# q and k of each head leave PSUM as one 128-row part, and DMAs place their rows

**Profiler page.** The page is one execution under the profiler, slowest core; times in us unless marked ns, Lnnn a source line. Parts: engine busy times, 40 slices in busy tenths (PEclk is TensorE's granted clock), DMA queues, the critical chain, the costliest instruction groups (busy, mean ns, idle before and its releaser), DMA issues.

```text
span 2968.2 us, 32664 instructions
## 1 busy us (share of the span) xinstructions
PE 2885.2 (97%) x12160; PEld 2342.1 (79%) x12160; DVE 2208.2 (74%) x3054; ACT 1736.3 (58%) x2171; POOL 410.4 (14%) x253
## 2 busy tenths in 40 slices
PE   5999999999999999999999999999999999999997
PEld 4887778887888878887788887888878888788886
DVE  5777777777777767777777777777777777777775
ACT  3777437764377643776447764477644775457653
POOL 2012010120111201111011110111110111101111
PEclk9999999999999999999999999999999999999999
DMA  8111211111121111211112121121201212112110
GB/s 300 60 47 51 71 50 58 47 51 71 50 68 40 49 70 50 75 33 56 63 50 75 40 75 36 61 68 40 79 35 54 68 40 79 43 47 76 29 40 29
DMA packets 88285, 179.96 MB, mean 61 GB/s; under 512 B 42560, under 2 KB 42816, under 8 KB 84672
## 3 DMA queue, kind: packets, MB, share of 16 engines
q1 hardware_dynamic: 88128, 177.88, 18.4%
HBM read 131.47 MB, written 28.02 MB: 54 GB/s over the span
## 4 chain that ended last, share of the span: by engine, by line
PE 88%; DVE 6%; issue 3%; ACT 2%; DMA 1%; POOL 0%; SPq 0%; POOLq 0%; DVEq 0%; ACTq 0%
PE ps_s L1187 9%; PE ps_s L1188 9%; PE ps_misc L1181 8%; PE ps_acc L1238 7%; PE ps_acc L1239 7%; PE ps_acc L1249 7%; PE ps_misc L1130 6%; PE ps_misc L1132 6%; PE ps_misc L1131 5%; PE ps_s L1131 4%; PE ps_s L1130 4%; PE ps_s L1132 4%; DVE el L912 3%; PE ps_misc L1383 2%; PE ps_misc L1384 2%
## 5 line engine op out<-in xcount | busy, mean ns | idle before, releaser
L622 ACT ACTIVATE eh<-ps_s 128x1024 fp32r<-128x1024 f32 (+1 forms) x640 | 601.3, 940 | 651.1 <-PE ps_s L1188 649.3
L865 DVE TENSOR_REDUCE mx_half<-ps_misc 128x1 f32<-128x512 f32 x960 | 653.2, 685 | 298.3 <-PE ps_misc L1181 290.5
L912 DVE TENSOR_TENSOR el<-ps_s,eh 128x1024 fp32r<-128x1024 f32 (+1 forms) x640 | 709.8, 1109 | 110.3 <-ACT ps_s L625 69.6
L625 ACT ACTIVATE ps_s<-ps_s 128x1024 f32<-128x1024 f32 (+1 forms) x640 | 597.5, 934 | 0.0
L1238 PE MATMUL ps_acc<-eh,vh 128*128 128x512 f32 x1024 | 404.7, 395 | 2.4 <-ACT hf L661 1.5
L1239 PE MATMUL ps_acc<-eh,vl 128*128 128x512 f32 x1024 | 403.5, 394 | 0.0
L1187 PE MATMUL ps_s<-q_hh,k_hl 128*128 128x512 f32 x896 | 360.6, 402 | 5.7 <-DVE el L912 2.5
L1188 PE MATMUL ps_s<-q_lm,k_h 65*128 65x512 f32 x896 | 355.6, 397 | 0.0
L1249 PE MATMUL ps_acc<-el,vh 128*128 128x512 f32 x1024 | 308.8, 392 | 0.1
L1181 PE MATMUL ps_misc<-k_hl,q_hh 128*128 128x512 f32 x704 | 286.5, 420 | 1.4 <-DVE mx_half L865 1.4
L1181 PEld LDWEIGHTS ps_misc<-k_hl,q_hh 128*128 128x128 f32 x704 | 213.2, 309 | 52.6 <-issue 21.9
(11 more groups left out here) (162 smaller groups left out, 4650.2 us busy)
## 6 DMA issues: line engine op xcount, KB each, us to landing
w_qk<-qk_hl SPq DMA_DIRECT2D x70, 512.0 KB, 3.6
w_v<-v_hl SPq DMA_DIRECT2D x22, 1024.0 KB, 6.8
x_in<-in_x SPq DMA_DIRECT2D x8, 2048.0 KB, 8.9
x_mid<-in_x SPq DMA_DIRECT2D x8, 2048.0 KB, 8.5
out<-x_mid SPq DMA_DIRECT2D x16, 1024.0 KB, 4.6
k_h<-k_hl SPq DMA_DIRECT2D x48, 256.0 KB, 3.0
x_r<-rden_row SPq DMA_DIRECT2D x32, 256.0 KB, 3.4
w_v<-v_hl SPq DMA_DIRECT2D x16, 512.0 KB, 5.5
```

Source lines behind the costliest of these rows:

```text
L622: nc.scalar.activation(eh[i % 2][:, 0:width], src, ACT.Exp, scale=scale).then_inc(e_hi, 1)
L865: drain(nc.vector.reduce_max(mx_half[h % 2][:, t, n : n + 1], misc(pair), AX_X), what)
L912: nc.vector.tensor_tensor(el[i % 2][:, 0:width], src, eh[i % 2][:, 0:width].bitcast(F32), ALU.subtract).then_inc(emptied, 1)
```

**Starting point.**

| what | value |
|---|---|
| time, median of 3 | 2969.67 us |
| the profiled execution's own time | 2970.17 us |
| its span | 2968.2 us |
| TensorE (PE) busy | 2885.2 us, 97% |
| VectorE (DVE) busy | 2208.2 us, 74% |
| ScalarE (ACT) busy | 1736.3 us, 58% |
| share of PE in the chain that ended last | 88% |
| mean granted clock of TensorE | 0.995 |
| copy of k's high rows to k_h1, issue to landing | 3.0 us (256 KB) |
| longest wait of PE, at the start (for VectorE's statistics) | 21.5 us |

**Task.**

```python
# layer 0, x: (8, 512, 32, 32), N = 1024, 8 heads of 64 channels
xn = group_norm(x, norm_w, norm_b)                 # 32 groups
qkv = einsum('bchw,oc->bohw', xn, qkv_w).reshape(B * 8, 3 * 64, N)
q, k, v = split(qkv, 3, axis=1)
attn = softmax(einsum('bct,bcs->bts', q * scale, k * scale), axis=-1)
h = einsum('bts,bcs->bct', attn, v).reshape(B, C, H, W)
x = einsum('bchw,oc->bohw', h, proj_w) + proj_b + x
# layer 1, one head, q = k of 64 channels, v of 512
q = k = einsum('dc,bcn->bdn', Wq, xf) + bq
attention = softmax(einsum('bdn,bdm->bnm', q, k), axis=-1)
v = einsum('ec,bcn->ben', Wv, xf) + bv
out = gamma * einsum('bcj,bij->bci', v, attention) + x
```

**Modification.** One ScalarE copy of all 128 rows makes the high parts of q and k in q_hh, one VectorE subtraction the low parts in q_lm. DMAs then move k's high rows to k_hl[0:D], k's low rows to k_hl[D:P], and copy q's high rows over the place where k's lay. The matmuls of the maxima wait for these transfers. All heads, not only the last, take their tiles as pairs of keys for one half of the queries, and each half waits for its own row of maxima. The maxima run 9 tiles ahead in place of 11, and the prologue is in another order. In layer 1 the sums of exponentials of the two halves get a buffer each (in the space of q_lm1), and VectorE's copies of the outputs of the first half stand ahead of the sums and of exp_lo of tile 8. The normalisation of the next image is spread over other tiles.

```diff
 
 
-MAX_AHEAD = 11
+MAX_AHEAD = 9
 
 
 PROLOGUE = (
-    ("v", 0), ("v", 1), ("qk", 0, 0), ("qk", 0, 1), ("v", 2), ("max", 0, 0), ("qk", 1, 0), ("max", 0, 1),
-    ("v", 3), ("max", 0, 2), ("qk", 1, 1), ("max", 0, 3), ("v", 4), ("max", 0, 4), ("max", 0, 5), ("v", 5),
-    ("max", 0, 6), ("max", 0, 7), ("v", 6), ("max", 1, 0), ("va", 7), ("max", 1, 1), ("vb", 7), ("max", 1, 2),
+    ("v", 0), ("v", 1), ("qk", 0, 0), ("qk", 0, 1), ("v", 2), ("qk", 1, 0), ("v", 3), ("max", 0, 0), ("qk", 1, 1), ("max", 0, 1),
+    ("v", 4), ("max", 0, 2), ("va", 5), ("max", 0, 3), ("vb", 5), ("max", 0, 4), ("max", 0, 5), ("va", 6), ("max", 0, 6),
+    ("max", 0, 7), ("vb", 6), ("va", 7), ("max", 1, 0), ("vb", 7),
 )
...
+NORM_Y = {5: (0,), 6: (1, 2), 9: (3,)}
+NORM_HI = {6: (0,), 7: (1,), 9: (2,), 10: (3,)}
+NORM_LO = {9: (0,), 11: (1,), 12: (2,), 13: (3,)}
...
-        e_sum = hf[:, half(0)]
+        e_sum = [ql_f[:, half(n)] for n in range(NH)]
...
+            def move_high(im, h, n):
+                s, c, done = slot_of(h), half(n), im * HEADS * NH + h * NH + n
+                sp.wait_ge(qk_hi, done + 1)
+                sp.dma_start(k_hl[s][0:D, c].bitcast(F32), q_hh[s][D:P, c].bitcast(F32)).then_inc(k_high_in, 16)
+
+            def move_low(im, h, n):
+                s, c, done = slot_of(h), half(n), im * HEADS * NH + h * NH + n
+                wait_drained(im, ("qk", h, n))
+                if done:
+                    sp.wait_ge(k_low_in, 16 * done)
+                sp.dma_start(k_hl[s][D:P, c].bitcast(F32), q_lm[s][D:P, c].bitcast(F32)).then_inc(k_low_in, 16)
+
+            def twin_q(im, h, n):
+                s, c, done = slot_of(h), half(n), im * HEADS * NH + h * NH + n
+                sp.wait_ge(k_high_in, 16 * (done + 1))
+                if done:
+                    sp.wait_ge(q_twin, 16 * done)
+                sp.dma_start(q_hh[s][D:P, c].bitcast(F32), q_hh[s][0:D, c].bitcast(F32)).then_inc(q_twin, 16)
+
+            def moves(im, h, n):
+                move_high(im, h, n)
+                move_low(im, h, n)
+                twin_q(im, h, n)
+
             def twin(im, h):
                 if h > 1:
-
                     wait_filled(im, ("s", h - 2, ST - 1))
-                else:
-                    wait_drained(im, ("qk", h, 1))
+                sp.wait_ge(k_high_in, 16 * (im * HEADS * NH + h * NH + NH))
                 sp.dma_start(k_h1[h % 2][0:D, :].bitcast(F32), k_hl[slot_of(h)][0:D, :].bitcast(F32)).then_inc(
...
+                if h < HEADS:
+                    sp.wait_ge(k_low_in, 16 * (im * HEADS * NH + h * NH + n + 1))
                 sp.dma_start(
                     q_lm[slot_of(h)][D : D + 1, half(n)].bitcast(F32), mx[h % 2][:, n * QT : (n + 1) * QT].bitcast(F32)
-                ).then_inc(row_back, 16)
+                ).then_inc(row_back[n], 16)
...
+                for n in range(NH):
+                    moves(im, 0, n)
                 load_wqk(2)
-                twin(im, 0)
-                wait_filled(im, ("qk", 1, 1))
+                for n in range(NH):
+                    moves(im, 1, n)
                 load_wqk(3)
-                twin(im, 1)
+                for h in range(2):
+                    twin(im, h)
                 for n in range(NH):
                     max_row(im, 0, n)
...
+                    if h + 2 < HEADS:
+                        move_high(b, h + 2, 0)
+                        move_low(b, h + 2, 0)
+                    if h:
                         return_inverses(b, h - 1)
+                    if h + 2 < HEADS:
+                        twin_q(b, h + 2, 0)
                     if h < LAST:
-                        for n in range(NH):
-                            max_row(b, h + 1, n)
+                        max_row(b, h + 1, 0)
+                    if h + 2 < HEADS:
+                        moves(b, h + 2, 1)
                     if h + 4 <= HEADS:
-                        wait_filled(b, ("qk", h + 2, 1))
                         load_wqk(h + 4)
                     if h == 5 and next_x is not None:
-                        wait_filled(b, ("qk", LAST, 1))
                         load_wqk(1)
                     if h + 2 < HEADS:
                         twin(b, h + 2)
+                    if h < LAST:
+                        max_row(b, h + 1, 1)
...
             def split_qk(im, h, n):
+
                 wait_filled(im, ("qk", h, n))
-                s, c, ps = slot_of(h), half(n), misc(pair_of(("qk", h, n)))
-                nc.scalar.activation(k_hl[s][0:D, c], ps[D:P, :], ACT.Copy).then_inc(k_hi, 1)
-                nc.scalar.activation(q_hh[s][0:D, c], ps[0:D, :], ACT.Copy).then_inc(q_hi, 1)
-
-            def twin_q(im, h, n):
-                s, c = slot_of(h), half(n)
-                act.wait_ge(q_hi, im * HEADS * NH + h * NH + n + 1)
-                nc.scalar.activation(q_hh[s][D:P, c], q_hh[s][0:D, c].bitcast(F32), ACT.Copy).then_inc(q_dup, 1)
+                nc.scalar.activation(q_hh[slot_of(h)][:, half(n)], misc(pair_of(("qk", h, n))), ACT.Copy).then_inc(qk_hi, 1)
...
-            def lo_k(im, h, n):
+            def lo_qk(im, h, n):
                 s, c, ps = slot_of(h), half(n), misc(pair_of(("qk", h, n)))
-                dve.wait_ge(k_hi, im * HEADS * NH + h * NH + n + 1)
-                nc.vector.tensor_tensor(k_hl[s][D:P, c], ps[D:P, :], k_hl[s][0:D, c].bitcast(F32), ALU.subtract)
-
-            def lo_q(im, h, n):
-                s, c, ps = slot_of(h), half(n), misc(pair_of(("qk", h, n)))
-                dve.wait_ge(q_hi, im * HEADS * NH + h * NH + n + 1)
-                drain(
-                    nc.vector.tensor_tensor(q_lm[s][0:D, c], ps[0:D, :], q_hh[s][0:D, c].bitcast(F32), ALU.subtract),
-                    ("qk", h, n),
-                )
+                dve.wait_ge(qk_hi, im * HEADS * NH + h * NH + n + 1)
+                drain(nc.vector.tensor_tensor(q_lm[s][:, c], ps, q_hh[s][:, c].bitcast(F32), ALU.subtract), ("qk", h, n))
...
-                        if j in (1, 5) and h < LAST:
+                        if j in (3, 7) and h < LAST:
                             full_max(b, h + 1, j // 4)
-                        if j == 1 and h + 2 < HEADS:
-                            lo_q(b, h + 2, 0)
-                            row_max(b, *maximum, only=1)
                         head_exp_lo(h, j)
                         if h and j == 1:
                             invert_denominators(h - 1)
-                        if maximum and not (j == 1 and h + 2 < HEADS):
+                        if maximum:
                             row_max(b, *maximum, only=1)
                         if h + 2 < HEADS and j in (0, 4):
-                            lo_k(b, h + 2, j // 4)
-                        if h + 2 < HEADS and j == 4:
-                            lo_q(b, h + 2, 1)
+                            lo_qk(b, h + 2, j // 4)
...
-                    if i == ST - 1:
-                        sum_high_part(0)
                     if i == ST:
                         copy_outputs()
+                        sum_high_part(0)
...
-                    add_exponentials(i)
-                    exp_lo(HEADS * ST + i, t1_drained, bank["s0"][:, half(i % 2)], HALF)
-                    if i == ST - 1:
-                        sum_low_part(0)
                     if i == ST:
                         for pair in MISC:
                             wait_filled(b, ("o", 0), pair)
                             drain(nc.vector.tensor_copy(hl_f[:, half(MISC.index(pair))], misc(pair)), ("o", 0), pair)
+                    add_exponentials(i)
+                    exp_lo(HEADS * ST + i, t1_drained, bank["s0"][:, half(i % 2)], HALF)
+                    if i == ST:
+                        sum_low_part(0)
...
-                        if n == 0 and t % (ST // NH) == 0:
-                            pe.wait_ge(q_dup, im * HEADS * NH + h * NH + t // (ST // NH) + 1)
+                        if n == 0 and t % QT == 0:
+                            pe.wait_ge(q_twin, 16 * (im * HEADS * NH + h * NH + t // QT + 1))
                         if t == 0:
-                            wait_drained(im, ("qk", h, n))
+                            pe.wait_ge(k_high_in, 16 * (im * HEADS * NH + h * NH + n + 1))
+                            pe.wait_ge(k_low_in, 16 * (im * HEADS * NH + h * NH + n + 1))
...
-            def key_tiles(h, j):
-
-                if h < LAST:
-                    return ((j, 0), (j, 1))
+            def key_tiles(j):
+
                 n, pair = divmod(j, ST // NH)
                 return ((2 * pair, n), (2 * pair + 1, n))
 
             def head_scores(im, h, j):
                 what = ("s", h, j)
                 wait_free(im, what)
+                if j % QT == 0:
+                    pe.wait_ge(row_back[j // QT], 16 * (im * (HEADS + 1) + h + 1))
                 if j == 0:
-                    pe.wait_ge(row_back, 16 * NH * (im * (HEADS + 1) + h + 1))
                     pe.wait_ge(qk_twin[h % 2], 16 * (im * (HEADS // 2) + h // 2 + 1))
```

(59 more changed lines are left out.)

**After the run.** Change in run time: -1.0%.

The kernel after takes 2938.51 us (median of 4 runs, 2937.39 to 2940.78). Its ratio to the kernel before (2969.59 us, median of 4) is 0.9896, with a 95% interval of 0.9879 to 0.9913. It is 31 us faster.

What follows compares the result with a forecast made beforehand. TensorE, busy for 97% of the span, was taken to bound the kernel, so only its gaps could be won: 18, 17 and 13 us, together 48 us off, with 10 us taken back, gave 2932 us, range 2908 to 2957.

Steps and rivals of the forecast that it cites:

- The term for that wait, 18 us: Turn from first to second half of layer 1: 18 of 21.0 us of TensorE's wait for VectorE's copies would go.
- The reason given for it: Turn in layer 1: copies go ahead of two other VectorE steps and should be done about when TensorE comes.
- The term for the heads, 30 us: Heads: some 17 us back from weight-load waits on el, and 13 us from the later of two gaps per head.
- its two gaps: Heads: el waits after q's subtraction before exp_lo, some 17 us; 48 gaps after a tile with both subtractions, 13 us.
- The third gap, which was called structural: Heads: earlier gap of 0.3 to 0.4 us, four matmuls after a maximum whose bank must be free; it stays.
- The 10 us taken back for extra semaphore waits and collisions: Up to three extra semaphore waits ahead of a head's first maxima, and new collisions, cost 10 us.
- The strongest rival, transfers that land late in each of 48 heads: Heads: chained transfers on one queue land about 1.5 us late, costing 72 us, about 2994 us; slower had chance 0.06.
- That ScalarE and VectorE time counts only where TensorE waits for it: Whole kernel: work taken from ScalarE and VectorE counts only at three places where TensorE waits, together 48 us.

**Why the prediction was right in direction, and its terms were not.**

The prediction had 2932 us, from a gain of 48 us with 10 taken back; measured were 2938.5 us, a gain of 31. It lay in the range by luck: its errors cancel. It looked for 30 of the 48 us in the heads, from the new path of q and k, and the runs found all of the net gain in layer 1.

**The main cause is the turn between the halves of layer 1.** There TensorE waited 3.0 us in seven of eight images for VectorE's copies of the finished outputs. The layer 1 part of the change alone, on the kernel before, took 2938.17 us, a ratio of 0.9885; the rest of the change alone took 2971.66 us, a ratio of 0.9994 (0.9984 to 1.0003). So the copies' place, the two sum buffers and the spread normalisation are all of the net gain.

**The term for that wait, 18 us, was too small: 31.6 us.** The prediction priced it by TensorE's recorded idle time, 2.6 us an image as a mean of eight. There were seven waits of 3.0 us and one of 0.18. From the last matmul's start to the next one's, each of the seven cost 3.1 us over the usual spacing. In six of them the clock also fell: the matmuls behind started 0.43 us apart in place of 0.23, a window of 4 us there had a granted clock of 0.61, mostly 1.2 GHz, and 1.4 to 1.6 us more were lost. In the seventh, image 4, the clock stayed at 1.00 behind the same wait, and the stage gained 3.1 us from the change in place of 4.5 to 4.8. With 12 unused matmuls put into the wait, clock 1.00 and spacing 0.23 us came back, and the kernel, whose wait was no shorter (3.8 us from the start of the last matmul of the scores to the next useful one, before 3.4), took 2961.91 us (ratio 0.9966). In the tiles of layer 1 of the first two images (the last row has the ratio of its own comparison, with 2969.59 us for the kernel before; the others were compared with 2972.88 us):

| kernel | tiles of layer 1, us | ratio of the time |
|---|---|---|
| before | 54.5 to 54.6 | 1 |
| before, unused matmuls in the wait | 53.2 | 0.9966 |
| before, copies ahead only | 51.4 to 51.5 | 0.9924 |
| before, normalisation spread only | 50.1 to 50.2 | 0.9896 |
| before, whole layer 1 part | 49.8 | 0.9885 |
| after | 49.8 | 0.9896 |

**The reason given for it was the lesser one.** The prediction said that the copies now go ahead of two other VectorE steps. That edit alone left a wait of 1.4 us and took 2950.21 us. Spreading the next image's normalisation alone, with the copies where they were, left 0.2 us and took 2941.82 us. In the tiles of layer 1 they saved 20.1 and 28.4 us, both together and the second sum buffer 31.6 us, so each alone does much of the same work. VectorE was behind at that place because 2.8 us of normalisation stood in tile 7, and the last image, which has none, waited only 0.18 us before too. The prediction read the sum of the wait, 21.0 us over 8, and not its eight instances.

**The term for the heads, 30 us, came out as 14.0 us by the stages, and yet its two gaps were sized about right.** The prediction took 17 us for a gap before the scores of the tile with the first half's subtractions, and 13 us for one behind the second half's. In the kernel before, the start-to-start times have 0.35 us over the usual spacing for the first, and for the second 0.07 and 0.21 us, 0.28 together, here in head 1 of image 3:

```profile
855.55 0.40 PE L1239 MATMUL ps_acc<-eh,vl 128*128 128x512 f32 x1
855.86 0.60 PE L1181 MATMUL ps_misc<-k_hl,q_hh 128*128 128x512 f32 x1
856.30 0.40 PE L1238 MATMUL ps_acc<-eh,vh 128*128 128x512 f32 x1
```

Both went in all 48 heads, 29 us by the sums of the tiles. The third gap, which was called structural, stayed and shrank from 0.33 to 0.26 us, here in the weight loads of the kernel after, at the first maximum of tile 1:

```profile
837.44 0.31 PEld L1193 LDWEIGHTS ps_misc<-w_v 128*128 128x128 f32 x1 [0.30 <-DVE mx_half L884]
```

What the term lacked stands against them. Running the maxima 9 tiles ahead in place of 11 moves four matmuls, 0.93 us, from each prologue into the heads, 7.5 us in all. And there are new waits for VectorE's reductions of maxima: 6.8 us at the end of tile 1 of head 2, and 4.0 us more than before in tile 5 of heads 5 and 6.

The one in head 2 can be followed in the trace, here in image 2 (queue, VectorE, TensorE):

```profile
500.05 0.58 SPq L527 DMA_DIRECT2D x_mid<-in_x  x1
502.79 0.52 SPq L492 DMA_DIRECT2D den_c<-hf  x1
...
509.58 0.20 DVE L952 RECIPROCAL rden_c<-den_c 128x8 f32<-128x8 f32 x1 [1.82 <-DMA den_c<-hf]
509.70 0.64 DVE L884 TENSOR_REDUCE mx_half<-ps_misc 128x1 f32<-128x512 f32 x1
...
510.39 0.62 PE L1193 MATMUL ps_misc<-k_hl,q_hh 128*128 128x512 f32 x1 [1.23 <-DVE mx_half L884]
```

The change puts VectorE's second reduction of tile 1 behind the reciprocal of the denominators; before, it stood ahead of it. In head 2 the small transfer of the denominators is issued 2.7 us behind the 2 MB load of x_mid and lands 6.8 us after its issue (5.6 to 6.8 us in the eight images), against a median of 2.0 us over all heads. In the kernel before it was issued 6.1 us behind that load there, and landed in 2.4 to 3.9 us. So VectorE waits, and TensorE for VectorE: 8.4 us of VectorE's time in eight waits, before 0.6 us in one. No run put the old order back.

**The 10 us taken back for extra semaphore waits and collisions were 20 us outside the heads, beside these 11 us in them.** The start and the prologues take 13.0 us more though they lost 7.5 us of work. Half of it is at the start of the program: TensorE waits 3.8 us and then 0.7 us for the DMAs that move head 0's rows of k and q, and about 5 us behind it run at a granted clock of 0.50, which is 1.2 GHz:

```profile
58.73 0.70 PE L1193 MATMUL ps_acc<-k_hl,q_hh 128*128 128x512 f32 x1 [3.79 <-DMA q_hh<-q_hh]
60.10 0.79 PE L1193 MATMUL ps_acc<-k_hl,q_hh 128*128 128x512 f32 x1 [0.68 <-DMA k_hl<-q_lm]
```

The window, with busy time and count of PE, PEld, DVE, ACT and POOL, granted clock, DMA share and GB/s:

```profile
60.70:65.70 5.00, 5.00 (x13) 3.93 (x12) 1.23 (x1) 0.00 (x0) 0.00 (x0) 0.50 0.57 176
```

With the 2 MB store of v's weights issued behind those moves in place of ahead of them, both waits went and the kernel took 2932.95 us (ratio 0.9865); 2.0 us of waiting for the row of maxima, a later transfer on that queue, came in their place. The Trainium skill (DMA: Bandwidth & Descriptors, "Queues, rings and completion order") has the order behind this: each DMA engine takes its descriptors in ring order. By that, a small move would stand behind a large one on its queue. The traces agree, with 7.4 us from the move of k to that of q behind the store and 3.2 us without it. The other half is 1.3 us in most later prologues, and 1.8 and 2.0 us in those of images 2 and 7. In the trace it stands at maxima that now follow each other more closely than VectorE reduces them (0.70 us of wait at one, in each image); no run took it away.

**The strongest rival, transfers that land late in each of 48 heads, did not come.** In the heads no wait of TensorE for a moved row is in the trace. The moves land 2.2 us after their issue (median), and the first maximum comes later. Outside the heads it came at the start, and once more with 0.36 us in the prologue of image 7. Extra semaphore waits cost nothing visible in the heads: the maximum that has three of them starts at most 0.07 us late.

**That ScalarE and VectorE time counts only where TensorE waits for it held.** ScalarE lost 164 us and VectorE 93 us. What came of it in the heads was the two gaps' 29 us, and the moves, the maxima and the prologue that came with it took that back: all of this together has a ratio of 0.9994. No run has the lighter engines without the moves.

**What to carry to other kernels.**

When one engine is busy for 97% of the span, look at each single instance of its longest wait, find the one instance that is short, and ask what work the others have in front of them: here the last image named the cause, and three lines of schedule alone gave a ratio of 0.9896. Price an idle stretch of TensorE with the matmuls behind it, by their start-to-start times and the granted clock, and not by the wait alone. When a ScalarE copy becomes a DMA, look at what large transfer is issued ahead of it on the same queue, above all at the start of the program. And where a step that waits for a small transfer moves ahead of a reduction that TensorE needs, look at how late that transfer can land, and not only at its median.

**What was not expected of the hardware.**

An idle stretch of 3.0 us took the clock to 1.2 GHz for about 3 us of work (0.61 granted over 4 us) in six of seven images, and not in the other (1.00). In the kernel with the layer 1 part undone the same stretch did so in five of seven, and in three of those for some 6 us of work. One of 2.46 us, elsewhere, was followed by a fall too (0.57 over 4 us), and one of 1.4 us at the first place in none of seven (1.00). What decides between the two is not shown. Twelve unused matmuls in the wait, 84 in the whole program, made the kernel faster: a ratio of 0.9966.

The transfer of the denominators, which lands in 2.0 us as a median, took 5.6 to 6.8 us in all eight cases in which a 2 MB load was issued 2.7 us ahead of it on the same queue, and 2.4 to 3.9 us where that load was issued 6.1 us ahead.
